# Moving the first group's state-space work into the last projection of a fused convolution, scan and RNN kernel

**Trace summary.** The page is one execution under the profiler, slowest core; times in us unless marked ns, Lnnn a source line. Parts: engine busy times, 40 slices in busy tenths (PEclk is TensorE's granted clock), DMA queues, the critical chain, the costliest instruction groups (busy, mean ns, idle before and its releaser), DMA issues.

```text
span 1195.0 us, 16884 instructions
## 1 busy us (share of the span) xinstructions
PE 1164.7 (97%) x5888; PEld 938.6 (79%) x5888; DVE 682.7 (57%) x1104; ACT 532.8 (45%) x768; POOL 326.7 (27%) x175
## 2 busy tenths in 40 slices
PE   5999999999799999999999999999999999999997
PEld 5769587785588888888888888888888888888886
DVE  5565565556755555655555655555555555655553
ACT  2443535446235454544545354545445453545431
POOL 1000000014333333444333333334443333333340
PEclk9999999999899999999999999999999999999999
DMA  9909266261222222222322222222223222222202
GB/s 317 331 5 349 72 207 219 71 233 36 71 71 71 71 71 70 70 70 71 100 89 91 70 70 70 70 70 70 70 79 96 91 85 70 70 70 71 71 36 70
DMA packets 81462, 121.17 MB, mean 101 GB/s; under 512 B 3936, under 2 KB 39776, under 8 KB 81440
## 3 DMA queue, kind: packets, MB, share of 16 engines
q1 hardware_dynamic: 81440, 120.87, 31.1%
HBM read 87.30 MB, written 33.55 MB: 101 GB/s over the span
## 4 chain that ended last, share of the span: by engine, by line
PE 96%; DVE 1%; POOL 1%; DMA 1%; ACT 0%; issue 0%; SPq 0%; POOLq 0%; DVEq 0%
PE bank L639 10%; PE bank L708 10%; PE bank L716 10%; PE bank L717 10%; PE bank L720 10%; PE bank L702 10%; PE bank L701 9%; PE bank L660 9%; PE bank L652 5%; PE bank L744 5%; PE bank L691 2%; PE bank L683 2%; PE bank L692 2%; PE bank L677 2%; POOL x_lo L311 1%; DMA vec<-vectors 1%
## 5 line engine op out<-in xcount | busy, mean ns | idle before, releaser
L311 POOL TENSOR_TENSOR x_lo<-x_f,x_hi 128x512 fp32r<-128x512 f32 x126 | 159.5, 1297 | 561.9 <-ACT x_hi L403 561.9
L416 ACT ACTIVATE h_f<-z_f 128x512 f32<-128x512 f32 x128 | 80.9, 632 | 294.7 <-DVE z_f L588 294.7
L716 PE MATMUL bank<-wh_hi,hT_hi 128*128 128x512 f32 x512 | 200.4, 391 | 0.0
L702 PE MATMUL bank<-wx_lo,x_hi 128*128 128x512 f32 x512 | 200.2, 391 | 0.0
L717 PE MATMUL bank<-wh_lo,hT_hi 128*128 128x512 f32 x512 | 200.2, 391 | 0.0
L701 PE MATMUL bank<-wx_hi,x_hi 128*128 128x512 f32 x512 | 199.6, 390 | 0.0
L598 DVE TENSOR_TENSOR hT_lo<-bank,hT_hi 128x512 fp32r<-128x512 f32 x128 | 88.6, 692 | 187.0 <-ACT hT_hi L420 187.0
L588 DVE TENSOR_TENSOR z_f<-bank,b_rows 128x512 f32<-128x512 f32 x128 | 88.5, 692 | 130.3 <-PE bank L720 129.0
L305 POOL TENSOR_TENSOR x_lo<-x_f,x_hi 128x2048 fp32r<-128x2048 f32 x32 | 148.3, 4634 | 11.9 <-PE bank L652 11.9
L708 PE MATMUL bank<-wx_hi,x_lo 128*128 128x512 f32 x512 | 144.5, 404 | 1.5 <-DVE x_lo L581 1.1
L720 PE MATMUL bank<-wh_hi,hT_lo 128*128 128x512 f32 x512 | 137.0, 389 | 0.0
(11 more groups left out here) (71 smaller groups left out, 1472.2 us busy)
## 6 DMA issues: line engine op xcount, KB each, us to landing
x_ring<-x_rev SPq DMA_DIRECT2D x64, 512.0 KB, 8.0
x_f<-x_dtb SPq DMA_DIRECT2D x32, 1024.0 KB, 8.3
out<-x_f SPq DMA_DIRECT2D x31, 1024.0 KB, 5.4
t_ring<-hankel SPq DMA_DIRECT2D x64, 256.0 KB, 7.3
w_f<-Wx SPq DMA_DIRECT2D x1, 1024.0 KB, 5.5
w_f<-Wh SPq DMA_DIRECT2D x1, 1024.0 KB, 5.0
out<-x_f SPq DMA_DIRECT2D x4, 256.0 KB, 2.3
wp_now<-Wp SPq DMA_DIRECT2D x4, 128.5 KB, 2.0
```

What stands on the lines that cost most here:

```text
L311: nc.gpsimd.tensor_tensor(x1_lo[:, c], x1_f[:, par, c], f(x1_hi[:, c]), ALU.subtract)\
L702: nc.tensor.matmul(z, x1_hi[:, k, s], wx_lo[:, k], start=False, stop=False)
L716: nc.tensor.matmul(z, hT_hi[:, k], wh_hi[:, k], start=start and k == 0, stop=False)
```

**Old kernel.**

| what | value |
|---|---|
| time, median of 3 | 1198.05 us (1197.93 to 1198.36) |
| the profiled execution: its time, its span | 1197.2 us, 1195.0 us |
| TensorE busy (matmul) | 1164.7 us, 97% of the span |
| VectorE, ScalarE, GpSimd busy | 682.7, 532.8, 326.7 us |
| TensorE's share of the chain that ended last | 96% |
| one bank of transposes (L652 x4), one projection (L660 x2), on the chain | 0.44 us, 0.86 us |
| u, high part (L677 x4) and low part (L683 x4), on the chain | 0.94 us, 0.94 us |
| the wait of the second group's low part of u for x_lo (L683 at 324.98 us) | 0.94 us |
| recurrent and input products at full clock (L716, L717, on the chain), each | 0.23 us |

**Computes.**

```python
# layer 0: a convolution whose kernel is cond, then a diagonal scan
conv = conv_b + sum(x_pad[:, k:k+L, :] * conv_w[k, 0] for k in range(K))   # K = 128 taps
proj = conv @ Wp + bp                         # 512 -> 128
B_t, C_t = softplus(proj[..., :N]), tanh(proj[..., N:])                    # N = 64
u = x @ Ws + bs
state = decay * state + dt * b_t * u_t        # over time;  y_t = c_t * state
x1 = x + (y @ Wo + bo)
# layer 1: a recurrence over the 128 steps
h = tanh(h @ Wh + x1_t @ Wx + b)              # h0 = cond
out = x1 + h
```

**Change tried.** The last projection becomes a function of its own on TensorE. Before iteration 27 it makes u of group 0. UB is bank 5, so the transposes of bank 29 go to bank 4 in place of 5. ScalarE and VectorE do tanh, u_copy, u, v, s and y among the last copies and adds, and the softplus of the first four banks is done at banks 4 to 10 in place of 17 to 27. GpSimd makes x_lo as soon as five banks are transposed; x1_f, x1_hi, x1_lo, h_f and z_f are placed behind the small tiles in SBUF so that this is safe. ScalarE splits group 1's x in four chunks. After the projection TensorE runs y @ Wo, then h0 @ Wh, then x1 @ Wx, then u of group 1 (before: h0 @ Wh, y @ Wo, x1 @ Wx with u of group 1 ahead of its low part). VectorE makes all four chunks of x1_lo of group 0 (before, two were GpSimd's), and adds banks 28 and 29 last.

```diff
--- before.py
+++ after.py
@@ -50,6 +50,8 @@
 
         bank = [ctx.enter_context(nc.psum_tensor(f"bank{i}", [P, 512], F32)) for i in range(8)]
         CONV, TURN, PROJ = bank[0:4], bank[4:6] + bank[0:2], bank[2:4] + bank[6:8]
+        LAST_TURN = [TURN[m % 4] for m in range(BANKS)]
+        LAST_TURN[29] = TURN[0]
         ZB, HB, XB, UB = bank[0:2], bank[2:4], bank[6:8] + bank[4:6], bank[5]
 
 
@@ -92,11 +94,6 @@
         x_f = sb(ctx, "x_f", [P, 2, KC, G, BATCH])
 
         x_lo = sb(ctx, "x_lo", [P, KC, G, BATCH], F32R)
-        x1_f = sb(ctx, "x1_f", [P, 2, KC, G, BATCH])
-        x1_hi = sb(ctx, "x1_hi", [P, KC, G, BATCH], F32R)
-        x1_lo = sb(ctx, "x1_lo", [P, KC, G, BATCH], F32R)
-        h_f = sb(ctx, "h_f", [P, D])
-        z_f = sb(ctx, "z_f", [P, D])
         u_lo = sb(ctx, "u_lo", [N, G * BATCH])
         u_sum = sb(ctx, "u_sum", [P, G * BATCH])
         c_f = sb(ctx, "c_f", [P, G * BATCH])
@@ -104,6 +101,11 @@
         s_f = sb(ctx, "s_f", [P, G, BATCH])
         y_f = sb(ctx, "y_f", [P, G * BATCH])
         y_hl = sb(ctx, "y_hl", [P, G * BATCH], F32R)
+        x1_f = sb(ctx, "x1_f", [P, 2, KC, G, BATCH])
+        x1_hi = sb(ctx, "x1_hi", [P, KC, G, BATCH], F32R)
+        x1_lo = sb(ctx, "x1_lo", [P, KC, G, BATCH], F32R)
+        h_f = sb(ctx, "h_f", [P, D])
+        z_f = sb(ctx, "z_f", [P, D])
 
 
         soft = [x_f[:, 1, i].rearrange("p t b -> p (t b)") for i in range(EARLY)]
@@ -297,7 +299,7 @@
             nc.gpsimd.tensor_copy(x_hi[:], x_f[:, 0]).then_inc(xhi_ready, 1)
             pool.wait_ge(hthi_ready, 1)
             nc.gpsimd.tensor_tensor(hT_lo[:], h0_f[:], f(hT_hi[:]), ALU.subtract).then_inc(htlo_ready, 1)
-            pool.wait_ge(turn_done, BANKS * KC)
+            pool.wait_ge(turn_done, BANKS * (KC - 1) + 5)
 
             def x_rest(g, par):
 
@@ -312,7 +314,8 @@
                       .then_inc(x1lo_ready, 1)
 
             x_rest(0, 0)
-            x1_rest(0, 0, range(KC // 2, KC))
+            pool.wait_ge(ylo_ready, 1)
+            pool.wait_ge(u_done, 1)
             x_rest(1, 1)
             with pool.Fori(0, GROUPS // 2 - 1) as pair:
                 for g, par in ((2 * pair + 1, 1), (2 * pair + 2, 0)):
@@ -343,7 +346,8 @@
             def copy_turned(c, m, k):
 
                 act.wait_ge(turn_done, BANKS * c + m + k + 1)
-                nc.scalar.activation(turned[:, k], TURN[k][:], ACT.Identity, bias=wp_now[:, 2 * P:2 * P + 1])\
+                bank_of_m = TURN[k] if not isinstance(c, int) else LAST_TURN[m + k]
+                nc.scalar.activation(turned[:, k], bank_of_m[:], ACT.Identity, bias=wp_now[:, 2 * P:2 * P + 1])\
                   .then_inc(turn_copied, 1)
 
             act.wait_ge(weights_ready, 2)
@@ -375,18 +379,6 @@
                 act.wait_ge(exp_ready, q + 1)
                 nc.scalar.activation(slot, slot, ACT.Ln, bias=1.0).then_inc(ln_ready, 1)
 
-            with act.Fori(0, 5) as i:
-                for k in range(4):
-                    copy_turned(KC - 1, 4 * i, k)
-            for q in range(EARLY):
-                for k in range(4):
-                    copy_turned(KC - 1, 20 + 4 * q, k)
-                soft_exp(q, soft[q])
-                soft_ln(q, soft[q])
-            nc.scalar.preload_act_table_set("exp_and_others")
-            for k in range(4):
-                copy_turned(KC - 1, 28, k)
-
             def split_x(g, par):
                 act.wait_ge(x_loaded[par], DMA * ((g - par) // 2 + 1) if isinstance(g, int) else (g - par) * (DMA // 2) + DMA)
                 wait(act, u_done, g)
@@ -402,11 +394,32 @@
                     act.wait_ge(x1_ready, KC * g + c + 1)
                     nc.scalar.copy(x1_hi[:, c], x1_f[:, par, c]).then_inc(x1hi_ready, 1)
 
-            act.wait_ge(turn_done, BANKS * KC)
-            tanh_c(0, 0)
-            u_copy(0)
-            split_x(1, 1)
+            def split_x_chunk(c):
+                act.wait_ge(x_loaded[1], DMA)
+                act.wait_ge(u_done, 1)
+                copied = nc.scalar.copy(x_hi[:, c], x_f[:, 1, c])
+                if c == KC - 1:
+                    copied.then_inc(xhi_ready, 1)
+
+            for m in range(BANKS):
+                copy_turned(KC - 1, m - m % 4, m % 4)
+                if m == 8:
+                    soft_exp(0, soft[0])
+                    soft_exp(1, soft[1])
+                if m == 10:
+                    soft_ln(0, soft[0])
+                    soft_ln(1, soft[1])
+                if m == 12:
+                    nc.scalar.preload_act_table_set("exp_and_others")
+                if m == 25:
+                    tanh_c(0, 0)
+                if m == 26:
+                    u_copy(0)
+                if m in (28, 29):
+                    split_x_chunk(m - 28)
             y_copy(0)
+            split_x_chunk(2)
+            split_x_chunk(3)
             x1_copy(0, 0)
 
             def steps(g, par, first, last, j):
@@ -511,20 +524,6 @@
                 nc.vector.scalar_tensor_tensor(out=v, in0=v, scalar=0.0, in1=slot[rows, :], op0=ALU.max, op1=ALU.add)\
                   .then_inc(b_ready, 1)
 
-            with dve.Fori(0, 4) as i:
-                for k in range(4):
-                    add_proj(KC - 1, 4 * i, k)
-            for m in range(16, BANKS):
-                add_proj(KC - 1, m - m % 4, m % 4)
-                if m in (17, 19):
-                    q = (m - 17) // 2
-                    for par in range(2):
-                        soft_abs(2 * q + par, par, soft[q])
-                if m in (23, 27):
-                    q = (m - 23) // 4
-                    for par in range(2):
-                        soft_sum(q, 2 * q + par, par, soft[q])
-
             def u_to_v(g, par):
                 dve.wait_ge(ulo_ready, g + 1)
                 rows = rows_of_b(par)
@@ -570,15 +569,33 @@
                                                    in1=x_f[:, par, c].rearrange("p t b -> p (t b)"),
                                                    op0=ALU.add, op1=ALU.add).then_inc(x1_ready, 1)
 
+            def last_add(m):
+                add_proj(KC - 1, m - m % 4, m % 4)
+
+            for m in range(24):
+                last_add(m)
+                if m == 4:
+                    dve.wait_ge(proj_added, BANKS * (KC - 1) + 4)
+                    for n in range(2 * EARLY):
+                        soft_abs(n, n % 2, soft[n // 2])
+                if m in (9, 10):
+                    for par in range(2):
+                        soft_sum(m - 9, 2 * (m - 9) + par, par, soft[m - 9])
             u_to_v(0, 0)
             for s in range(G):
                 state(0, s)
             state_to_y(0)
+            last_add(24)
+            last_add(25)
             y_rest(0)
+            for m in (26, 27, 30, 31):
+                last_add(m)
             x1_sum(0, 0, range(KC))
-            for c in range(KC // 2):
+            for c in range(KC):
                 dve.wait_ge(x1hi_ready, c + 1)
                 nc.vector.tensor_tensor(x1_lo[:, c], x1_f[:, 0, c], f(x1_hi[:, c]), ALU.subtract).then_inc(x1lo_ready, 1)
+            last_add(28)
+            last_add(29)
 
             def steps(g, par, first, last, j):
                 for s in range(G):
@@ -666,7 +683,6 @@
 
                 pe.wait_ge(proj_added, BANKS * (c + 1) - 2)
             convolution(KC - 1)
-            projection(KC - 1)
 
 
             def u_first(g):
@@ -688,6 +704,8 @@
                 pe.wait_ge(yhi_ready, g + 1)
                 pe.wait_ge(ylo_ready, g + 1)
                 for c in range(KC):
+                    if isinstance(g, int) and g == 0 and c == 1:
+                        pe.wait_ge(proj_added, BANKS * (KC - 1) + 30)
                     nc.tensor.matmul(XB[c][:], wo_hi[:, bass.ts(c, P)], y_hl[:], start=True, stop=False)
                     nc.tensor.matmul(XB[c][:], wo_lo[:, bass.ts(c, P)], y_hl[:], start=False, stop=True)\
                       .then_inc(wo_done, 1)
@@ -720,16 +738,42 @@
                     mm = nc.tensor.matmul(z, hT_lo[:, k], wh_hi[:, k], start=False, stop=stop and k == KC - 1)
                 return mm
 
-            pe.wait_ge(weights_ready, 2)
-            u_first(0)
-            u_second(0)
-            pe.wait_ge(weights_ready, 4)
+            def last_projection():
+
+                turned_before = BANKS * (KC - 1)
+                added_before = BANKS * (KC - 1)
+                pe.wait_ge(conv_copied_act, BANKS // 2 * KC)
+                pe.wait_ge(conv_copied_dve, BANKS // 2 * KC)
+                pe.wait_ge(wp_loaded, DMA * KC)
+                for m in range(BANKS + LAG):
+                    if m == 27:
+                        pe.wait_ge(turn_copied, turned_before + 26)
+                        pe.wait_ge(weights_ready, 4)
+                        u_first(0)
+                        u_second(0)
+                    if m < BANKS:
+                        if m == 29:
+                            pe.wait_ge(turn_copied, turned_before + 29)
+                        for i in range(PER_BANK):
```

(17 more changed lines are left out.)

**Estimate beforehand.** Between projections and recurrence the kernel was taken to be bound by a serial chain, not TensorE's work. Gain 9.1 us, minus 3.5 lost, less 0.4 for handovers, is 5.2 us: 1192.8 us, range 1189.6 to 1195.6.

**Effect.** New time over old: 0.9972, so close to no change.

The changed kernel took 1194.88 us (median of 20 runs, 1193.14 to 1196.42), the kernel before 1198.09 us beside it (20 runs, 1197.79 to 1199.35). The ratio is 0.9972, 95% interval 0.9965 to 0.9979: 3.2 us less, 2.5 to 4.2 by the interval. The profiled execution took 1194.89 us, with a span of 1192.7 us against 1195.0. That is 2.3 us and not 3.2, as the profiled execution of the kernel before (1197.2 us) was shorter than any of its 20 runs.

What follows compares the result with a forecast made beforehand.

Steps and rivals of the forecast that it cites:

- handovers: A deduction of 0.4 us from the net gain, with no place in the kernel given.
- The chain: From the add of bank 23 to the first z: about 20.3 us, 9.1 us earlier than before.
- The loss: In the last projection, softplus held beside GpSimd's wx_lo and wh_lo subtractions: TensorE loses an estimated 3.5 us.
- the steady loop: The repeated recurrence steps after the start: claimed unchanged, with no gain or loss.
- The other side: Both softplus stages locked out behind successive GpSimd operations, stalls reaching 10 us: about 1199 us; slower given 0.03.

**Why the prediction was nearly right, and which term was too small.**

The forecast was 1192.8 us, 5.2 us less than before; the change brought 3.2 us (1194.88 us). It had two main parts, a gain of 9.1 us in the chain from the last projections to the first RNN step, and a loss of 3.5 us earlier, in the projection; 0.4 us more was taken off for handovers, for which no row was given. Below, "bank 23" is VectorE's add of the 24th of the projection's 32 banks, and "the first z" is the add with which VectorE takes up the products of the first RNN step, ahead of its tanh. Measured, the chain gained 9.0 us and the projection lost 6.4, so the first z came 2.6 us earlier.

**The chain: held.** The forecast took 20.3 us from the add of bank 23 to the first z, by adding TensorE's remaining work at full clock (18.3 us; the terms as printed add up to 18.4) and about 2 us of waits. It was 20.4 us, against 29.4 before: a gain of 9.0 us. TensorE's idle of 5.92 us before y @ Wo is gone, and so is the fall of the clock to 0.50 that came with it. The waits were to be for y's low part (y_hl) and for x1_lo. None was for x1_lo; the largest, 1.23 us, was for VectorE's add of bank 26, which stands behind y_hl, and y_hl behind ScalarE's copy of the last bank. One part of the gain is the new order of the products: with h0 @ Wh put back ahead of y @ Wo, nothing else changed, the same distance took 22.3 us and the kernel 1196.38 us. Another is the early softplus, which alone shortened the distance to 26.2 us. What the rest of the rearrangement brings piece by piece (u among the projections, the early x_lo, x1_lo on VectorE alone) was not measured.

**The loss: right cause, wrong size.** The forecast said that the softplus instructions, moved forward by some ten microseconds, would fall beside GpSimd's splits of Wx and Wh and stand still, and that TensorE would lose an estimated 3.5 us. It lost 6.4 us (bank 23 was added at 298.83 us, not 292.42). This is the main cause of the measured outcome: of the 9.0 us gained in the chain, 6.4 are given back before it begins. Two runs show it. When GpSimd's work on Wh was made to wait until the sums were written, the pairs of sums took 1.39 us each in place of 2.98 and 5.31, TensorE was never idle at that place, bank 23 came at 293.79 us, and the kernel took 1189.27 us, 8.4 us below the kernel before. When the early softplus was put alone into the kernel before, the same idle of 3.51 us appeared and the kernel was 2.6 us slower (1200.29 against 1197.66).

The Trainium skill's page "SBUF — State Buffer", section "Who interferes with whom", has this rule: VectorE and GpSimd share a pair of SBUF ports that one instruction holds to its end, and a VectorE instruction blocks against it in a two-port mode, or when it has two SBUF inputs and the GpSimd instruction reads SBUF. This case's trace agrees: a pair of sums with two SBUF inputs took 5.31 us beside GpSimd's subtraction for Wh, and an add with a PSUM input took its 0.69 us beside the same subtraction.

**What the 3.5 us left out.** The forecast counted waiting only. But after TensorE's idle of 3.51 us its granted clock fell as well: over 285 to 290 us it was 0.66, a mixture of its two levels, 1.2 and 2.4 GHz; one projection took about 1.7 us on the chain and not 0.86. The kernel that had only the early softplus shows the price: it had the same idle, its clock stayed at 1.00, and it reached bank 23 1.8 us sooner, some 1.7 us of it by the clock. The rest of the miss is in the waiting for GpSimd, which in that kernel delayed bank 23 by 4.6 us and not by 3.5. The forecast set the sums against GpSimd's subtraction for Wh alone; the first pair met its cast for Wh, a copy with rounding, as well (2.98 us in place of 1.39).

**After the first z.** At the first z the lead was 2.6 us. The forecast set u of group 1, now behind z (0.9 us), against the end of its wait for x_lo (0.94 us). By the second RNN step the lead was 2.9 us (its tanh began at 327.70 us, before at 330.59), a little better than even. The forecast also took the steady loop as unchanged. Over the remaining 126 steps it shrank to 2.3 us (tanh of the last step at 1186.66, before 1188.92), by about 0.02 us a group of four steps. The same loss stands in the trace with GpSimd held (7.8 us at the second step, 7.1 at the last), and in that of the early softplus alone (1.5 us behind, then 2.2), whose steady loop is the old one. So these traces do not show that the change makes the loop slower; the one trace of the kernel before may be of a short execution. The cause stays open.

**The other side.** The way to a slower kernel was seen as stalls reaching 10 us. That was the right mechanism; with the clock it cost 6.4 us.

**What to carry to other kernels.**

Before work is moved forward into a stage that looks idle, lay it beside GpSimd's timeline and not only beside that of its own engine: an instruction that reads and writes SBUF alone can cost all that is left of the GpSimd instruction it meets (here one sum took 4.2 us in place of 0.7). Where the order is free, the cheap cure is one wait on GpSimd: here a hold of 3.5 us, of which 0.4 came back as a wait, was worth 5.2 us (8.4 - 3.2, each against its own runs of the kernel before; 4.8 us between the two traces). And lay out each engine's order of work: here y waited over 2 us for ScalarE, which had the last banks to copy first. When a stall of a few microseconds on TensorE is priced, add what the clock may take after it.

**What the runs showed of the hardware.**

The same wait does not always bring the clock down. An idle of 3.51 us on TensorE ended with a clock of 0.66 over the next five microseconds in the changed kernel, and with 1.00 in the kernel with the early softplus alone; an idle of 3.02 us later in that same kernel did halve it (0.51 at 316 to 318 us). In the kernel with h0 @ Wh first the idle was 3.52 us and the clock 0.66. The changed kernel's 20 runs fall into three groups that go with the mean granted clock. Five of them took 1193.14 to 1193.96 us with a mean granted clock of 0.999, eight took 1194.45 to 1195.17 us at 0.997 or 0.998, and seven took 1195.99 to 1196.42 us at 0.996 or 0.997. With GpSimd held, which removed the wait, all four runs lay at 0.998 or 0.999. That the groups differ by whether the clock fell after such a wait is likely but not shown, as only one of the 20 has a trace: that of 1194.89 us, with the fall, in the middle group. Either way the time of this kernel varies by some 3 us from run to run, and a single run of it can mislead.

In the Trainium skill, page "TensorE: Matmul & The Clock Gate", section "Part 1: The HAM clock gate", the point near the start of a kernel at which the clock rises is said to vary from run to run of one kernel. The traces here show a variation in whether it falls in the middle of a kernel: 0.66 in two kernels and 1.00 in a third, after the same wait.

GpSimd pays too where it meets a sum. In the changed kernel its cast of h0 (128x512), which the second sum of a pair overlaps, took 1.07 us, and the cast of x_hi behind it 2.35 us; in the run with GpSimd held, away from the sums, they took 0.63 and 1.92 us.
